# Spreading VectorE's work for one group of sort columns over four steps in a graph network kernel

## What was changed

In phase 0 alone, a group's position one-hots are made in step `t`, the product with the high key in step `t + 1`, that with the low key in `t + 2`, and the tile one-hot of each column three steps after the column's own step. Before, all of a group's wide operations and its first tile one-hot were in one step. The 200 columns of that sort are laid over 195 steps in place of 200. PE takes a column eight steps after the column's own step as before, and closes the sort at the same step as before. The other phases and the first sort are made up of the same operations in the same order as before.

```diff
     def at_step(m, c):
-        return c * (TS[m] - ENDING) // CCS[m + 1]
+        return c * (TS[m] - ENDING - (5 if m == 0 else 0)) // CCS[m + 1]
...
+            def sort_places(s, c):
+                places, _ = ring_of(s)
+                dve.wait_ge(s_sortfree, c + (G + col0(s)))
+                V.tensor_tensor(places[:, c // G % FR, :, :], iota_g16[0:EP, :, :], over_places(pos_p[s % 2], c),
+                                ALU.is_equal).then_inc(s_ohp, 1)
+
+            def sort_key(s, c, k):
+                places, into = ring_of(s)
+                r = c // G % FR
+                if k == 0:
+                    dve.wait_ge(s_ohp, (c + col0(s)) // G + 1)
+                V.tensor_tensor(into[k][:, r, :, :], places[:, r, :, :], over_places((hi16, lo16)[k][s % 2], c), ALU.mult)
+
             def sort_fields(s, c, group, r):
                 places, into = ring_of(s)
-                dve.wait_ge(s_sortfree, c + (G + col0(s)))
-                V.tensor_tensor(places[:, r, :, :], iota_g16[0:EP, :, :], over_places(pos_p[s % 2], c),
-                                ALU.is_equal).then_inc(s_ohp, 1)
+                sort_places(s, c)
                 if s < CH:
-                    dve.wait_ge(s_ohp, group + col0(s) // G + 1)
-                    V.tensor_tensor(into[0][:, r, :, :], places[:, r, :, :], over_places(hi16[s % 2], c), ALU.mult)
-                    V.tensor_tensor(into[1][:, r, :, :], places[:, r, :, :], over_places(lo16[s % 2], c), ALU.mult)
+                    sort_key(s, c, 0)
+                    sort_key(s, c, 1)
...
+            def sort_side(t):
+                for late in range(3):
+                    for c in columns_at(0, t - late):
+                        if c % G == 0:
+                            sort_places(1, c) if late == 0 else sort_key(1, c, late - 1)
+                for c in columns_at(0, t - 3):
+                    sort_tile(1, c)
...
                     if m + 1 < NS:
-                        for c in columns_at(m, t):
+                        if m == 0:
+                            sort_side(t)
+                        for c in columns_at(m, t) if m else ():
                             if c % G == 0:
                                 sort_fields(m + 1, c, c // G, c // G % FR)
                             sort_tile(m + 1, c)
```

## What the kernel has to compute

```python
h = relu(layernorm(x))
x = x + segment_sum((h @ W0)[src] * edge_weight[:, None], dst) + b0
h = relu(layernorm(x))
xt = einsum('ni,rio->rno', h, W1)              # 8 relation types
x = x + relu(segment_sum(xt[edge_type, dst], src) + b1)
```

## Where the time went without the edit

| | before |
|---|---|
| time, median of 3 runs (lowest, highest) | 1238.66 us (1236.0, 1239.0) |
| profiled execution, its time | 1243.43 us |
| span of that execution | 1241.5 us |
| VectorE busy | 1010.7 us (81%) |
| PE matmul busy | 1006.0 us (81%) |
| GpSimd busy | 863.2 us (70%) |
| ScalarE busy | 742.3 us (60%) |
| chain that ended last, by engine | VectorE 35%, PE 30%, GpSimd 10%, issue 10% |

### Its profile

One profiled execution on the slowest core, in us unless ns is written; L12 is line 12 of the kernel. 1 busy time (PEld: TensorE's weight loads), 2 busy tenths in 40 slices (PEclk: granted clock), 3 DMA queues, 4 the chain that ended last, 5 costly groups with the idle time before them and its releaser, 6 DMA issues.

```text
span 1241.5 us, 22643 instructions
## 1 busy us (share of the span) xinstructions
PE 1006.0 (81%) x5476; PEld 746.7 (60%) x5476; DVE 1010.7 (81%) x3611; ACT 742.3 (60%) x1929; POOL 863.2 (70%) x873
## 2 busy tenths in 40 slices
PE   4488969888898769999999977888777777777665
PEld 3377847776677548777788755565455554434332
DVE  7999979999999897768777659999978776555554
ACT  4799729999899346655665369884788760000000
POOL 1687747777777677777777037777777777777774
PEclk9799969999899979999999989998899888777987
DMA  5011223333333536666676243333333333444443
GB/s 153 2 24 37 41 71 99 103 103 102 100 104 100 157 94 187 198 202 191 193 208 199 99 140 104 104 104 104 105 103 102 104 106 110 119 121 119 119 122 91
DMA packets 81117, 144.17 MB, mean 116 GB/s; under 512 B 17494, under 2 KB 55860, under 8 KB 80996
## 3 DMA queue, kind: packets, MB, share of 16 engines
q0 software_dynamic: 40096, 103.20, 30.4%
q1 hardware_dynamic: 40900, 39.55, 9.6%
HBM read 109.61 MB, written 32.99 MB: 115 GB/s over the span
## 4 chain that ended last, share of the span: by engine, by line
DVE 35%; PE 30%; POOL 10%; issue 10%; ACT 7%; DMA 6%; DVEq 1%; POOLq 0%; ACTq 0%; SPq 0%
PE bank L1255 14%; PE bank L1370 10%; POOL rows L479 10%; DVE x_sb L914 9%; DMA rows<-table,idx 6%; ACT oh_f L532 6%; DVE oh_m L899 5%; DVE oh_t L847 5%; PE bank L1236 3%; DVE oh_p L835 3%; DVE oh_f L840 2%; DVE oh_m L902 2%; DVE pos_acc L722 1%; DVEq L906 1%; DVE mask L687 1%
## 5 line engine op out<-in xcount | busy, mean ns | idle before, releaser
L479 POOL DMA_INDIRECT rows<-table,idx x784 | 766.6, 978 | 307.3 <-issue 210.3
L1255 PE MATMUL bank<-rows,oh_m 128*128 x1808 | 624.6, 441 | 162.9 <-DMA rows<-table,idx 53.2
L1255 PEld LDWEIGHTS bank<-rows,oh_m 128*128 128x128 f32 x1808 | 318.6, 209 | 291.7 <-issue 267.8
L914 DVE TENSOR_TENSOR x_sb<-x_sb,bank 128x256 f32 x904 | 373.3, 413 | 8.2 <-PE bank L1255 6.7
L1236 PE MATMUL bank<-oh_t,oh_f 125*128 125x220 bf16 (+3 forms) x2425 | 320.3, 253 | 15.1 <-ACT oh_f L532 14.8
L532 ACT ACTIVATE oh_f<-oh_p,ew_part 125x128 bf16<-125x128 f16 x800 | 305.7, 693 | 37.0 <-DVE oh_p L835 36.9
L532 ACT ACTIVATE oh_f<-oh_p,hi 125x128 f16<-125x128 f16 x400 | 270.5, 676 | 83.4 <-DVE oh_p L835 83.0
L1236 PEld LDWEIGHTS bank<-oh_t,oh_f 125*128 125x128 f16 (+1 forms) x2425 | 258.6, 119 | 98.0 <-ACT oh_f L532 17.2
L532 ACT ACTIVATE oh_f<-oh_p,lo 125x128 f16<-125x128 f16 x400 | 271.6, 679 | 0.0
L847 DVE TENSOR_SCALAR oh_t<-iota_t,pos_t 125x220 bf16<-125x220 f16 (+3 forms) x725 | 202.8, 299 | 37.4 <-PE bank L1255 36.4
L902 DVE TENSOR_SCALAR oh_m<-iota_p,local 128x128 f32<-128x128 f32 x464 | 144.3, 311 | 76.3 <-PE bank L1255 75.2
(11 more groups left out here) (175 smaller groups left out, 641.7 us busy)
## 6 DMA issues: line engine op xcount, KB each, us to landing
table<-stage SPq DMA_DIRECT2D x100, 256.0 KB, 2.9
rows<-table,idx POOLq DMA_INDIRECT x784, 2.8
table<-stage SPq DMA_DIRECT2D x25, 128.0 KB
x_sb<-in_x_dram SPq DMA_DIRECT2D x1, 3072.0 KB
out_dram<-rows SPq DMA_DIRECT2D x24, 128.0 KB
w_sb<-in_L_gnn_weight_dram SPq DMA_DIRECT2D x2, 1024.0 KB, 8.1
scattered<-pay,place POOLq DMA_INDIRECT x75, 2.6
w_sb<-in_L_gnn_weight_dram SPq DMA_DIRECT2D x1, 256.0 KB, 17.2
```

The lines of the kernel that those rows point to most:

```text
L479: pool.indirect_dma_start(out=ring_rows(s)[:, g % RR, :], out_offset=None, in_=table[:, :], in_offset=bass.IndirectOffsetOnAxis(ap=idx[s % ...
L914: V.tensor_tensor(acc[:, ds(off, D)], acc[:, ds(off, D)], message_bank(s, t), ALU.add).then_inc(s_acc, 1)
L1255: TE.matmul(message_bank(m, t), oh_m[:, (MS[m] + t) % OR, :], rows_flat[m][:, ds(slot, D)], start=True, stop=True).then_inc(s_msg, 1)
```

## Expected

VectorE was taken to set the pace, ScalarE close behind. Savings of 4.8 us (drain) and 2.4 us (PE's last steps) made 7.2 us at most, about 6 us after ScalarE's share: 1232.7 us, range 1227.5 to 1238.2 us.

## Measured

About level: a run takes 0.21% more time than it did.

| | before | after |
|---|---|---|
| median of 20 runs (lowest, highest), us | 1238.60 (1236.00, 1241.89) | 1241.74 (1237.49, 1243.53) |
| ratio of the times, with its 95% interval | | 1.0021 (1.0014 to 1.0028) |
| profiled execution, its time, us | 1243.43 | 1241.12 |
| span of that execution, us | 1241.5 | 1238.0 |

The kernel became slower, by 0.21%, that is 2.6 us. The two profiled executions stand the other way round. That of before is above all 20 runs of its kernel. So the two traces are good for the order of events and for single stages, and the totals are taken from the medians.

A forecast was written before the change was run, and what follows sets the result against it.

The forecast's parts named there:

- VectorE sets the pace of the phase: Adding up the first chunk while sorting the second, 180 to 418 us: VectorE, 29.68 of 30 us busy, limits, ScalarE close behind.
- the drain behind the one-hot: VectorE, phase 0: the high key's wait for the position one-hot's result goes, 0.12 us in each of 40 groups, 4.8 us.
- PE's last five steps before the close lose their 0.47 us of sorting: PE at the end of phase 0: sorting its last column five steps earlier saves 0.47 us a step, 2.4 us together.
- nearly all of it reaches the end: After the sort's close: what follows waits on it and moves along, so nearly all of about 6 us reaches the end.
- no work is added: Phase 0: the change neither adds nor removes work; only the drain behind the position one-hot goes.
- The way to a slower kernel that was named, 1242.7 us: ScalarE limits outside the ranking; five steps at about 0.8 us stay behind its last field, costing 4 us; slower had chance 0.06.

## Review

### Why the prediction was wrong

Foretold were 1232.7 us, from 1227.5 to 1238.2 us; measured were 1241.74 us against 1238.60 us.

**That VectorE sets the pace of the phase: half of the truth.** VectorE was 99% busy, ScalarE nearly as full, and the chain of waits went along VectorE. But GpSimd's 196 gathers of the first chunk stand back to back for about 255 us, from 169.4 us to 424.7 us in the first trace of the kernel before, with 0.30 us from one to the next and never a wait. GpSimd looked 77% busy only because that gap is not counted as work. The two chains ended almost together in the kernel before (with every sixth gather from the 33rd on left out it became only 1.7 us faster), so neither a higher busy share nor the chain of waits alone could tell which would hold when the other got shorter. **This is the main cause that nothing was gained:** the sort's work on VectorE, from its first to its last group, fell from 225.4 to 216.8 us, while the last gather was issued 254.3 us after the first one before and 253.7 us after the change. With those gathers left out in both kernels, the change turns from 2.6 us slower into 2.9 us faster, and the next chunk's index comes 5.1 us sooner.

**That the drain behind the one-hot (the pause before the high key, which waits for the one-hot's result) costs 0.12 us a group, 4.8 us in all: about right.** With the spreading alone, over the old 200 steps, the sort's work on VectorE is 5.6 us shorter from its first group to its last.

**That PE's last five steps before the close lose their 0.47 us of sorting: right in itself, off the path.** PE had no more sorting to do in them, but waited for rows. The rows of the gather that starts at 408.44 us landed 2.80 us later, and the message followed at 411.47 us.

**That nearly all of it reaches the end: the step that failed.** The decoding starts 4.9 us sooner, 412.88 in place of 417.82 us. But the messages behind it are in PE's order before the index, and need gathers that GpSimd issues at its own pace. Counted from the chunk's first gather, the next index came after 257.3 us on average in four traces with the wide operations in one step, and after 257.6 us in three with them spread. With every sixth gather left out it came after 256.1 us before the change and after 250.8 us with it. With all gathers the gain was turned into waits of PE: between 395 and 430 us of the changed kernel's first trace it stands idle before messages for 1.2 us that the profile puts down to the rows, and for 4.4 us that it puts down to nothing. That these are rows too is read from the times at which the rows landed.

**That no work is added: wrong by 20 waits, and these are at least half of the loss.** Spread over steps, 20 operations have a second semaphore to wait for, and this second wait is an instruction of its own. Time minus span, 1.90 to 2.00 us in every execution timed for the experiments of the kernels without them, is 3.30 us in the median of the changed kernel, and the trace has one more block of instructions loaded 2.4 us after the span's end. The kernel before with 20 idle waits had 3.16 us and that block; the changed kernel with 19 of the 20 taken out by another order had 1.91 us and no such block. So 1.3 of the 2.6 us lie behind the last work and come with the 20 waits, not with the spreading. The Trainium skill, "Runtime: NRT & Kernel Launch", section "Instruction fetch mechanics", says that a program streams in blocks of 16 KiB and that crossing into the next block is mostly hidden. The late block of 0.02 MB agrees in size; here it was loaded 2.4 us behind the last work, with nothing beside it to hide it. That the later end is due to this load is argued: in the traces with the block the end lies 3.08 to 3.15 us behind the span, in those without it 1.93 to 2.26 us. Why VectorE's added waits bring a block on queue 8 is not shown.

**What remains, about 1 us within the span, is not settled.** The changed kernel's median of the span is 1238.5 us in both sets, that of the kernel before 1236.8 to 1237.9 us. Two candidates are both seen. The kernel before with the 20 idle waits has 1.1 us more in its span too, without a stage that explains it; its whole loss, 0.18% (0.09 to 0.27%), takes in the 0.21% of the change, so the waits alone would do. And the wide operations, spread, overlap 123 to 126 gathers in place of 72 to 76. But a touched gather is 70 to 78 ns above 0.945 us then, in place of 88 to 109 ns. The lengthened ones are nearly all among those at whose start a wide operation is running, and these are 52 to 58 in place of 39 or 40. Over all 196 gathers that makes 0.7 us more on average (195.5 us in three traces of spread operations against 194.8 us in four of the others), which is smaller than what single executions scatter by. That gathers can set the time is shown more strongly by the changed kernel with the tile one-hots ahead of the key products: 93 of its gathers start beside a wide operation, its gathers sum to 201.36 us, and it takes 1245.34 us, 6.6 us more than the kernel before, though VectorE is through about as early. The Trainium skill, "SBUF — State Buffer", section "Who interferes with whom", states that a VectorE instruction with two inputs in SBUF contends with a GpSimd instruction that reads SBUF. The traces agree, in that the wide operations have two such inputs, the gather's indices lie there, and the gathers that start beside them are the long ones (144 to 190 ns above 0.945 us on average, the untouched 13 to 20 ns). The page infers that such products do not hold up the making of a transfer's descriptors; for these indirect gathers the 1.24 and 1.09 us beside 0.95 us speak against that.

**The way to a slower kernel that was named, 1242.7 us, is not what happened,** though its time is close. It had ScalarE as the limit and 4 us of steps left behind its last field. ScalarE's last field of this sort began at 401.7 us in place of 410.7 us, so it was not the limit.

### What to carry to other kernels

Before a shorter chain is counted as a gain, look for a second chain that ends at the same place: an engine that issues transfers back to back is full at 77% busy, and the regular gap between its transfers is the sign. Sum the transfers of the stage and hold them against the stage, whatever the busiest engine is. When work on VectorE is moved about beside GpSimd's gathers, count how many gathers start while a wide two-input operation is running, and count the added wait instructions.

### What the runs showed of the hardware

- The same three wide operations, in the same steps, lengthened the gather chain by 6 us when their order against a short operation in the step was another, and 19 waits were gone (201.36 against 195.21 us for 196 gathers). 93 gathers started beside a wide operation in place of 52.
- A gather was longer by the more, the longer a wide operation still ran when it started. In eight traces the median was 0.30 us more with 0.40 to 0.45 us to go (45 gathers), 0.10 us with 0.20 to 0.25 us to go (70 gathers) and nothing with 0.10 to 0.15 us to go (101 gathers). The 17 gathers at whose start the operation had only just begun, with 0.55 us or more to go, were not longer.
- 20 wait instructions on a condition already met moved the end behind the span by 1.2 us (3.16 against 1.94 us), and with them one block of instructions was loaded after the last work. The span does not show this; the time does.
- Single executions of one kernel scatter by up to 7 us (1238.62 to 1245.90 us with the spreading alone), and the one that was profiled can lie outside the middle of them: the first trace of the kernel before is of 1243.43 us, the second of 1237.65 us.
